# Fillers before the second half, a spill in eight parts, and some sums moved, in a layer with convolution, attention and router

## What was changed

Six edits. Ahead of part 16 the router products of part 15 are issued before the part's transposes, followed by 14 products into a bank whose content is later overwritten. In parts 8, 10, 12 and 14 one sum goes from VectorE to GpSimd. Each query unit sends its own eighth to DRAM. Two of the eight columns of `wo_group(0)` come after the last two weighted sums. The residual sum of piece 30 goes to GpSimd and piece 30 is finished before the gate of piece 31. The silu of piece 31 is done in halves.

```diff
+NKEEP = 14
...
+        def router_item(q):
+            if 0 <= q < len(parts):
+                pt, i = parts[q]
+                e = q % 3
+                nc_ = 4 if pt < 2 else 2
...
+                    mm(p_lg[0:64, lg], rwT[:, c, :], eb_[:, cc, 0:w],
+                       c == 0, c == NCH - 1, *k_eo[q % 2], k_rw[c // 16], skip=True)
+                    rd["rt"] = mm(p_lg[64:128, lg], rwT[:, c, :], ob_[:, cc, 1:w + 1],
+                                  c == 0, c == NCH - 1, tok=(cc == nc_ - 1), skip=True)
+                eo_free[e] = [*k_v[nc_ * i], rd["rt"]]
...
         for st_ in range(len(parts) + 2):
+            if st_ == 16:
+
+                router_item(15)
+                PE.wait(*k_v[0])
+                for z in range(NKEEP):
+                    mm(bank(0)[:, 0:256].rearrange("p (h f) -> p h f", h=2), vset(1, 0, 0),
+                       vset(1, slice(0, 2), 0), True, True)
...
-                tt(DV, vout(1), cq(E0), cq(cw(bO)), ALU.add, k_ec, k_oc, tok=False)
-                k_v2 = tt(DV, vout(2), cq(cw(bO)), cq(E0), ALU.subtract)
+                if pt == 1 and i % 2 == 0:
+                    k_v0 = tt(GP, vout(1), E0, O1, ALU.add)
+                else:
+                    tt(DV, vout(1), cq(E0), cq(cw(bO)), ALU.add, k_ec, k_oc, tok=False)
+                k_v2 = tt(DV, vout(2), cq(cw(bO)), cq(E0), ALU.subtract, k_ec, k_oc)
...
+            if st_ != 16:
+                router_item(st_ - 1)
...
                 k_kh = proj_unit(n, kind, g, 0 if kind == "q" else 8)
+                if kind == "q":
+                    k_qsp = GP.dma(S("sQS"), d_qh[:, 1024 * g:1024 * g + 1024], kh[:, g, :], k_kh)
                 if g == UNITS - 1:
                     if kind == "q":
-                        k_qsp = GP.dma(S("sQS"), d_qh, kh.rearrange("p c t -> p (c t)"), k_kh)
                         q_load(0)
...
-        def wo_group(G):
+        def wo_group(G, cols):
             PE.wait(a[4 * G + 3]["o"], a[4 * G + 11]["o"], k_wo)
-            for c in range(8):
+            for c in cols:
...
-        wo_group(0)
+        wo_group(0, range(6))
         at_pv(7)
         at_pv(15)
-        wo_group(1)
+        wo_group(0, range(6, 8))
+        wo_group(1, range(8))
...
-                o_tok[m] = tt(GP if m < NM - 2 else DV, gw[i], gw[i], xg[i], ALU.add, m_tok[m], x_tok[m])
+                o_tok[m] = tt(GP, gw[i], gw[i], xg[i], ALU.add, m_tok[m], x_tok[m])
...
-                           g_tok[m], s_half[h])
+                           g_half[h], s_half[h])
...
+            if m == NM - 1:
+                finish(m - 1)
             z_tok[m] = DV.do(lambda e, i=i, t=t, sb0=sb0: e.scalar_tensor_tensor(
...
-            g_tok[m] = act(gw[i], gw[i], AF.Silu, z_tok[m], bias=t_scb[:, t:t + 1])
+            if m < NM - 1:
+                g_tok[m] = act(gw[i], gw[i], AF.Silu, z_tok[m], bias=t_scb[:, t:t + 1])
+            else:
+                for h in range(2):
+                    g_half[h] = act(gw[i][:, h, :], gw[i][:, h, :], AF.Silu, z_tok[m],
+                                    bias=t_scb[:, t:t + 1])
...
-            if m >= 1:
+            if 1 <= m < NM - 1:
                 finish(m - 1)
```

More of the change, by code:

```diff
@@ L482, in build_program @@
         parts = [(0, i) for i in range(8)] + [(1, i) for i in range(8)] + [(2, i) for i in range(16)]
+        def router_item(q):
[3 more added lines that the diff above has]
+                nc_ = 4 if pt < 2 else 2
+                w = 512 // nc_
+                eb_ = esb[e].rearrange("p (c f) -> p c f", c=nc_)
+                ob_ = osb[e].rearrange("p (c f) -> p c f", c=nc_)
+                for cc in range(nc_):
+                    c = nc_ * i + cc
+                    lg = slice(128 * pt, 128 * pt + w)
+                    mm(p_lg[0:64, lg], rwT[:, c, :], eb_[:, cc, 0:w],
[3 more added lines that the diff above has]
+                eo_free[e] = [*k_v[nc_ * i], rd["rt"]]
         PE.wait(k_edge)
         for st_ in range(len(parts) + 2):
+            if st_ == 16:
[4 more added lines that the diff above has]
+                       vset(1, slice(0, 2), 0), True, True)
             if st_ < len(parts):
@@ L576, in build_program @@
                 conv0(i // 2, 2 * (i % 2) + 1)
-        n_done = UNITS
+        k_rt = rd["rt"]
         k = act(t_pbh[:], t_pb[:], AF.Copy, k_pbl)
@@ L1041, in build_program @@
         s_half = [None, None]
+        g_half = [None, None]
         w_last = []
```

## The computation

```python
xn = layernorm(x)                                     # over 4096 columns
c = conv3(xn, conv_w) + conv_b                        # 4096 -> 3072, three taps along the rows
q, k, v = split(c, 3)                                 # 1024 each
qh, kh, vh = q @ wq + bq, k @ wk + bk, v @ wv + bv    # 16 heads of 64
p = softmax(where(causal, qh @ kh.T / 8, -1e9))       # within blocks of 128 rows
s = ((p @ vh) @ wo + bo) @ proj_w + proj_b            # 1024 -> 4096
score = softmax(xn @ router_weight.T + router_bias)   # 64 experts
w = score where among the 8 highest, else 0
g = silu(xn * sum(w) + w @ expert_bias)
out = x + s * g
```

## Where the time went without the edit

| what | us |
|---|---|
| median of 3 runs (lowest to highest) | 1069.52 (1068.99 to 1071.19) |
| the profiled execution / its span | 1070.04 / 1068.4 |
| TensorE busy | 1013.4 (95%) |
| VectorE busy | 719.5 (67%) |
| ScalarE / GpSimd busy | 427.1 / 250.8 |
| VectorE busy in the stretch from 70 to 80 us | 9.69 of 10 |
| transfer of the queries to DRAM, issued at 379.09 us, as waited for | 12.31 |
| 16 router products at full clock, at 73.52 us | 1.10 |

### Profiler output for the unedited kernel

One profiled execution on the slowest core, in us unless ns is written; L12 is line 12 of the kernel. 1 busy time (PEld: TensorE's weight loads), 2 busy tenths in 40 slices (PEclk: granted clock), 3 DMA queues, 4 the chain that ended last, 5 costly groups with the idle time before them and its releaser, 6 DMA issues.

```text
span 1068.4 us, 16573 instructions; the slowest of 8 cores (1062.4 to 1068.4 us)
## 1 busy us (share of the span) xinstructions
PE 1013.4 (95%) x5300; PEld 475.1 (44%) x5300; DVE 719.5 (67%) x1062; ACT 427.1 (40%) x685; POOL 250.8 (23%) x315
## 2 busy tenths in 40 slices
PE   1759999999999999999999999999999999999997
PEld 1645544444444444444444444444444444433333
DVE  5897778767776246767776447787878754456565
ACT  4647633333332332333333256555556412034332
POOL 0754310001222000112112100001210100467764
PEclk9898999999999998999999999999999999999999
DMA  9944347789998598988988666767777878988773
GB/s 279 347 141 112 104 147 242 231 244 283 313 308 281 178 270 262 303 309 293 311 279 301 204 210 227 243 231 260 225 249 248 283 246 232 296 307 292 253 261 145
DMA packets 62361, 265.77 MB, mean 249 GB/s; under 512 B 7554, under 2 KB 7826, under 8 KB 60098
## 3 DMA queue, kind: packets, MB, share of 16 engines
q1 hardware_dynamic: 48340, 216.16, 61.2%
q0 software_dynamic: 13792, 48.44, 14.5%
q10 hardware_dynamic: 144, 0.12, 0.0%
HBM read 234.44 MB, written 30.43 MB: 248 GB/s over the span
## 4 chain that ended last, share of the span: by engine, by line
PE 85%; DVE 7%; issue 3%; DMA 2%; ACT 2%; DVEq 0%; SPq 0%; ACTq 0%
PE PS L219 83%; DVE AL L226 4%; PE PS L223 2%; DVE AL L268 2%; DMA AL<-cw 1%; DMA AL<-x 1%; ACT AL L230 1%; ACT PS L232 1%; DVE tNm L772 0%; DVEq L58 0%; SPq L72 0%; DVE tNmh L287 0%; DVE tRr L785 0%; DVE AL L963 0%; DVE tMv L275 0%
## 5 line engine op out<-in xcount | busy, mean ns | idle before, releaser
L219 PE MATMUL PS<-AL 128*128 128x512 bf16 (+4 forms) x4736 | 947.8, 368 | 6.5 <-DVE AL L226 3.5
L219 PEld LDWEIGHTS PS<-AL 128*128 128x128 bf16 (+3 forms) x4736 | 426.4, 102 | 516.1 <-issue 49.6
L226 DVE TENSOR_TENSOR AL<-AL 128x512 bf16<-128x512 f32 (+2 forms) x583 | 404.5, 722 | 150.2 <-PE PS L219 98.9
L230 ACT ACTIVATE AL<-AL 128x1024 bf16<-128x1024 f32 (+1 forms) x205 | 215.8, 1055 | 344.1 <-PE PS L219 302.6
L226 POOL TENSOR_TENSOR AL<-AL 128x512 bf16<-128x512 f32 (+1 forms) x78 | 119.8, 1543 | 84.6 <-ACT AL L230 56.1
L226 DVE TENSOR_TENSOR AL<-PS,AL 128x512 bf16<-128x512 f32 (+2 forms) x129 | 104.8, 813 | 38.2 <-PE PS L219 21.0
L230 ACT ACTIVATE AL<-PS 128x512 f32<-128x512 f32 (+2 forms) x88 | 55.9, 669 | 53.5 <-PE PS L219 27.6
L1067 DVE SCALAR_TENSOR_TENSOR AL<-AL,tSc,PS 128x1024 f32<-128x1024 f32 x32 | 41.0, 1280 | 53.8 <-PE PS L219 53.8
L223 PE MATMUL PS<-tCst,AL 128*128 128x128 f32 (+2 forms) x272 | 42.7, 302 | 32.4 <-DVE AL L226 12.4
L230 ACT ACTIVATE AL<-AL,tScb 128x1024 f32<-128x1024 f32 x32 | 36.8, 1151 | 83.0 <-DVE AL L1067 83.0
L230 ACT ACTIVATE AL<-PS,tCst 128x512 bf16<-128x512 f32 (+1 forms) x56 | 36.4, 680 | 61.7 <-PE PS L219 61.6
(11 more groups left out here) (67 smaller groups left out, 250.7 us busy)
## 6 DMA issues: line engine op xcount, KB each, us to landing
AL<-cw SPq DMA_DIRECT2D x192, 768.0 KB, 6.4
AL<-x SPq DMA_DIRECT2D x16, 1024.0 KB, 28.6
AL<-x POOLq DMA_DIRECT2D x32, 512.0 KB, 5.9
out<-AL SPq DMA_DIRECT2D x31, 512.0 KB, 3.4
AL<-pw POOLq DMA_DIRECT2D x16, 512.0 KB, 7.6
AL<-pw SPq DMA_DIRECT2D x16, 512.0 KB, 6.0
wbs<-AL POOLq DMA_DIRECT2D x28, 256.0 KB, 6.9
AL<-wbs SPq DMA_DIRECT2D x24, 256.0 KB, 10.2
```

Of the source, the lines that this page charges most:

```text
L219: return PE.do(lambda e: e.matmul(out, lhsT, rhs, start=start, stop=stop, skip_group_check=skip), *toks, tok=tok)
L226: return eng.do(lambda e: e.tensor_tensor(out, a, b, op), *toks, tok=tok)
L230: return AC.do(lambda e: e.activation(out, in_, func, bias=bias, scale=scale), *toks, tok=tok)
```

## A guess before measuring

TensorE, busy 95% of the span, was taken to bound the kernel. Terms 6.2 + 3.8 + 1.6 + 0.9 = 12.5 us off 1069.5 gave 1057.0; half a microsecond for other cores made 1057.5 us, range 1054 to 1062.

## Measured

The edit saved 0.95% of the run time.

The kernel after takes 1059.66 us (median of 4 runs, 1059.12 to 1059.76) beside 1069.44 us of the kernel before in the same comparison: ratio 0.9905, 95% interval 0.9887 to 0.9922. The forecast was 1057.5 us with a range of 1054 to 1062. One profiled execution of it took 1059.76 us, with spans of 1055.0 to 1058.2 us on the eight cores; the kernel before had 1062.4 to 1068.4.

The account below looks back on a forecast made before the run.

Parts of the forecast that it names:

- Spill: Convolution weights behind the queries: spill in eight parts removes 3.3 us of idle time and 3.0 us of clock, 6.2 us.
- Four sums from VectorE to GpSimd: Ahead of the second half, VectorE the limit: moving four sums of about 0.63 us starts TensorE 2.4 us earlier.
- Fillers and earlier router products: In TensorE's 4.7 us gap at the second half's start: they should hold the clock at full level, 1.4 us.
- Two columns of the first output group behind the last weighted sums: Behind the last weighted sums: two output groups cover TensorE's wait of 1.6 us.
- The end: End of kernel: the 1.23 us sum of piece 30 leaves VectorE's chain; silu leaves a gain of about 0.9 us.
- The feared other side: Query units: small spills collide with weight loads, TensorE waits 2.1 us each, 17 us lost, 1074 us; slower chance 0.03.
- the start: Start of the second half: TensorE's start 2.4 us earlier plus 1.4 us from the clock, together 3.8 us.

## Looking back

### Why the prediction was right in its direction and too large by 2 us

The main cause of the outcome is the spill of the queries. As one transfer of 2 MB it took the DMA engines from the convolution's weight loads just when TensorE needed them: on the slowest core the weights got 1.49 MB in 12 us in place of 3.14, a load landed after 12.8 us in place of 6.3, and TensorE idled for about 3 us and then ran at half clock. In eight parts, each sent behind its query unit, all of that is gone; that edit alone made the kernel 5.2 us faster (ratio 0.9952, 0.9938 to 0.9965), out of 9.8 for the whole change. The forecast was 12.0 us off.

Point by point:

- *Spill, forecast 6.2 us: right in its mechanism, too large in size.* It was read from the profile of one of the two cores that pay most. The stretch from the last query bias to the evacuation of column 9 went from 52.41 to 45.86 us there, 6.55 us. On the mean of the cores it is 4.35 us, and behind the change another core is the slowest, one that had paid only 2.5 us (48.36 to 45.85). The kernel's time with this edit alone, 5.2 us less, lies between; its interval of 3.7 to 6.6 us still holds the forecast. It is the largest shortfall on the mean of the cores, and about 1 of the missing 2 us in the kernel's time.
- *Four sums from VectorE to GpSimd, forecast 2.4 us: right.* The last normalization coefficients, which TensorE's start of the second half hangs on, come 2.27 us earlier on the mean of the cores. With these sums alone put back on VectorE they come 2.7 us later again, and the kernel takes 3.7 us longer (ratio 0.9940 in place of 0.9905); why the loss is larger than the shift stays open.
- *Fillers and earlier router products that "should hold the clock at full level", forecast 1.4 us: they held it on some of the cores and for a part of the time, and the kernel's time hardly shows it.* The fillers stand in the gap that the coefficients end. On the slowest core they hold the clock there, but a few microseconds later TensorE stands idle again for 3.34 us, since VectorE's six sums of the convolution weights, 5.12 us, come ahead of the one that frees a PSUM bank; this second gap is the wait that the prediction left out. The granted clock fell from 1.00 to 0.50, from 2.4 to 1.2 GHz, and the 8 router products behind it took 1.98 us as before. On five of the eight cores it had fallen to 0.50 to 0.56 before that, while the fillers ran. Taking the fillers out again and putting the router products back gave a ratio of 0.9909 beside 0.9905, which the intervals can't tell from nothing or from 1.4 us. On the mean of the cores, over four executions of it and eight of the kernel after, the span was 1058.4 us without and 1056.9 to 1057.0 with them, 1.4 to 1.6 us, and the granted clock from 70 to 100 us was 0.83 without and 0.91 to 0.92 with them. So the size was about right for an average core. With 30 further fillers in the second gap the kernel took 1058.88 us beside 1060.54, 1.66 us less, though the intervals of the ratios overlap. The Trainium skill, "TensorE: Matmul & The Clock Gate", Part 1, says that the throttled state is the default and that activity releases it; the trace of the slowest core agrees (1.00 while the fillers ran, 0.50 behind the idle stretch of 3.34 us).
- *Two columns of the first output group behind the last weighted sums, forecast 1.6 us: right.* The gap of 1.64 us in TensorE's work is gone, and the stretch from column 9 to the first piece is 1.68 us shorter. It was not run alone, and the same stretch differs by up to 1.1 us between kernels with the same program in it (501.64 to 502.72 us).
- *The end (the sum of piece 30 on GpSimd, silu in halves), forecast 0.9 us: about right.* VectorE ends its work 0.86 us earlier behind the same last piece; 0.20 us of it is lost again up to the end of the span, which leaves 0.66. These edits were not run alone either.
- *The feared other side did not come.* It was that eight small spills would collide with the weight loads and stop each query unit. They do slow the loads: between 360 and 376.5 us, while the queries are computed, a load of 768 KB landed after 7.8 us in the median in place of 4.8 on the slowest core. But TensorE did not wait for them: from 329.78 us on it worked for 90.60 us without a gap, across all eight.

With 4.35 in place of 6.2 for the spill, and 2.04 in place of 3.8 for the start, the mean of the cores gains 8.73 us in the two profiled executions; the slowest core's span, a different core in each, went from 1068.4 to 1058.2. The shortfall of the start is less certain than that of the spill: two kernels with the start unchanged reached the last query bias 0.57 and 1.03 us later than the kernel before did in its profile, which would make it 2.6 to 3.1 us. Over several executions of each kernel beside each other, the mean span of the cores falls by 9.8 us with the whole change (1066.64 to 1056.87) and by 3.7 us with the spill alone (1066.66 to 1062.97).

Part of the spill's gain comes from its form. With the eight parts issued together, where the one transfer stood, the kernel still gained 0.29% of the 0.48%, and the weights got 1.94 MB in 12 us. One transfer moved 2.10 MB in 144 packets, about 15 KB each, beside weight packets of about 1.49 MB / 273 = 5.5 KB; seven late parts moved 1.74 MB in 523, about 3.3 KB each. The Trainium skill, "DMA: Bandwidth & Descriptors", section "Queues, rings and completion order", says that each DMA engine takes turns between its queues packet by packet; the trace agrees in direction, as the queue with the larger packets got the larger share (2.10 against 1.49 MB) and lost it with smaller ones (1.74 against 1.94), though the two queues did not move equal numbers of packets. That the packet size alone does it is not shown: the eight late parts were also issued one by one, over some 4 us.

### What to carry to other kernels

A large store to DRAM that nobody waits for can still stop the compute engine, through loads that share the DMA engines with it: look at how long the loads take to land around it, and send it in parts as its data become ready; smaller packets may help too, which no run here shows by itself. When fillers are to hold the clock, follow the engine's timeline beyond the gap to be filled until it is steadily busy: here the clock fell again behind a second gap a few microseconds later. Look at it on every core, since the clock fell in different places on different cores. Where cores differ, take the gain of an edit from the mark of every core, not only from the slowest one; the mean of the cores' spans over several executions showed 1.4 to 1.6 us that the kernel's time could not tell from nothing.

### What the runs showed of the hardware that was not expected

What a load got of the DMA engines beside a store changed with the form and the time of the store: on the slowest core of each kernel a 768 KB load took 12.8 us to land beside one store with packets of some 15 KB, 10.1 us beside the same bytes as eight stores in packets of some 3.3 KB, issued over some 4 us, and 6.3 us with the store nearly done.

The same program shows different clocks on different cores in one execution. From the last coefficients to the last query bias, the same work, the cores took between 294.99 and 297.82 us in one execution of the kernel after. Its slowest core was at half clock from 76 to 82 us and again from 90 us, while in another execution the slowest core held 1.00 from 76 to 84 us and fell behind that. A single core's trace is one draw from that range.
